# Distance attention with eight-row heads, one sequence per array half, and the mask added after the scores

**Profiler page.** How to read it: one execution, slowest core, us unless ns; L and a number is a source line. 1 busy time by engine, 2 the same in 40 slices (tenths; PEclk the granted TensorE clock), 3 DMA queues, 4 the chain that set the end, 5 groups by cost and what they waited for, 6 DMA issues and landing times. The chain is left out here.

```text
span 3278.0 us, 69180 instructions
## 1 busy us (share of the span) xinstructions
PE 3045.7 (93%) x23314; PEld 2465.9 (75%) x23378; DVE 2641.6 (81%) x9063; ACT 1909.0 (58%) x4229; POOL 354.0 (11%) x476
## 2 busy tenths in 40 slices
PE   5999999999999999999999997589999999899997
PEld 4788888888788888888888875467777777777775
DVE  3788888888888888888888876389988888888885
ACT  1465655665665565565565565256666666666664
POOL 1011111011011111111111111001111111111110
PEclk9999999999999999999999986589999999999998
DMA  2000000000000000000000000100000000000000
GB/s 83 9 8 8 9 7 8 9 9 6 9 9 6 9 9 6 9 9 6 9 9 6 6 1 0 35 5 11 14 13 11 12 13 11 12 11 12 11 13 17
DMA packets 51660, 37.64 MB, mean 11 GB/s; under 512 B 23430, under 2 KB 50119, under 8 KB 51208
## 3 DMA queue, kind: packets, MB, share of 16 engines
q1 hardware_dynamic: 51336, 33.63, 3.9%
HBM read 29.41 MB, written 4.19 MB: 10 GB/s over the span
## 5 line engine op out<-in xcount | busy, mean ns | idle before, releaser
L357 POOL TENSOR_TENSOR ta_Dd<-ta_Dd,ta_rT 128x512 f32<-128x512 f32 (+1 forms) x128 | 185.3, 1469 | 677.2 <-DVE ta_Dd L469 677.2
L733 PE MATMUL psum<-ta_cin,ta_w 128*128 128x384 f32 x640 | 220.4, 490 | 10.7 <-DVE ta_cin L403 10.2
L453 DVE TENSOR_TENSOR_SCAN ta_R<-ta_cont,ta_E 128x1536 f32<-128x1536 f32 x64 | 214.4, 3350 | 0.3 <-ACT ta_E L605 0.3
L812 PE MATMUL psum<-ta_KT,ta_QT 128*64 128x256 f32 (+1 forms) x1024 | 182.4, 499 | 0.0
L1375 PE MATMUL psum<-ly_tokT,ly_w 128*128 128x256 f32 x512 | 132.9, 405 | 51.7 <-DVE ly_OR L1067 51.7
L754 PE MATMUL psum<-ta_cin,ta_w 128*128 128x256 f32 x640 | 179.4, 435 | 0.0
L733 PEld LDWEIGHTS psum<-ta_cin,ta_w 128*128 128x128 f32 x640 | 116.6, 190 | 82.0 <-issue 12.2
L396 DVE TENSOR_REDUCE ta_mx<-ta_Ss 128x8 f32<-128x512 f32 (+1 forms) x128 | 115.8, 947 | 53.8 <-ACT ta_Ss L565 53.8
L784 PEld LDWEIGHTS psum<-ta_cin,ta_w 128*128 128x128 f32 x1280 | 155.2, 193 | 3.4
L784 PE MATMUL psum<-ta_cin,ta_w 128*128 128x128 f32 x1280 | 155.4, 276 | 0.0
L798 PEld LDWEIGHTS psum<-ta_cin,ta_w 128*128 128x128 f32 x1280 | 153.0, 191 | 3.2
(11 more groups left out here) (293 smaller groups left out, 8202.6 us busy)
## 6 DMA issues: line engine op xcount, KB each, us to landing
ta_xin<-in_x_dram SPq DMA_DIRECT2D x64, 192.0 KB, 2.5
ly_wsel<-in_r_wr_dram SPq DMA_DIRECT2D x64, 129.0 KB, 2.1
out_dram<-ly_fin SPq DMA_DIRECT2D x128, 32.0 KB, 2.0
ta_w<-in_w_dram SPq DMA_DIRECT2D x1, 1280.0 KB
ta_w<-in_w_dram SPq DMA_DIRECT2D x1, 960.0 KB
ta_posg<-in_c_pos_dram SPq DMA_DIRECT2D x1, 768.0 KB
ta_cont<-in_c_cont_dram SPq DMA_DIRECT2D x1, 768.0 KB
ta_w<-in_w_dram SPq DMA_DIRECT2D x1, 640.0 KB
```

What stands on the lines that cost most here:

```text
L357: i = pool.tensor_tensor(e, e, spread(rT[:, (par - 4) % 2, 8 * k:8 * k + 8], n), ALU.mult)
L453: dve.tensor_tensor_scan(R[:, 0:SA][:, ::-1], cont[:, ::-1], E1[:, ::-1], 0.0, ALU.mult, ALU.add).then_inc(s["scanned"], 1)
L733: i = pe.matmul(c1, w1[:, kh * 3 + 1], cin1[:, par % 2, 0:3, :, kh:kh + J], start=kh == 0, stop=False)
L812: i = pe.matmul(S[64 * g:64 * g + 64, base:base + 4 * n], QT[:, f, T * g + HALF * k:T * g + HALF * k + HALF], KT[:, f, :, T * g:T * g + n] ...
```

**Old kernel.**

- time, median of 3 runs: 3,285.11 us (3,276.07 to 3,290.09)
- the profiled execution's own time: 3,279.78 us
- its span, first to last instruction: 3,278.0 us
- TensorE matmul busy (PE): 3,045.7 us, 93%
- TensorE weight load busy (PEld): 2,465.9 us, 75%
- VectorE busy (DVE): 2,641.6 us, 81%
- ScalarE busy (ACT): 1,909.0 us, 58%
- GpSimd busy (POOL): 354.0 us, 11%
- mean granted TensorE clock: 0.944

**Computes.**

```python
hid = layernorm(low + sqrt_beta**2 * (x - low) + x)     # low: causal 5-tap convolution of x
q, k, v = proj(q_w, q_b), proj(k_w, k_b), proj(v_w, v_b)
scores = einsum('bhqd,bhkd->bhqk', q, k) / sqrt(dk)
mask = tril(ones((s, s), bool))
p_ = softmax(where(mask, scores, -1e32)) * mask
dist = sqrt(clip((p_.sum(-1, keepdims=True) - cumsum(p_)) * pos, 0))
effect = clip(exp(dist * -softplus(gammas)), 1e-5, 1e5)
p = softmax(where(mask, scores * effect, -1e32))        # first row set to 0
out = einsum('bhqk,bhkd->bhqd', p, v) @ out_w.T + out_b
```

**Change tried.** Each of Q and K is now projected with 64 output partitions per sequence, the second sequence into partitions 64 to 127, so a head has eight partitions. ScalarE copies K eight times, each time scaled by a column `hm` that is 1 on the partitions of one head (of either sequence) and 0 elsewhere, so that a score product with 64 contraction rows picks out one head in each stretch of columns. Sequence `g` uses the rows and the output columns `64 g` to `64 g + 63` of the array. The six score products (three banks, two sequences) open the banks and the masks are added behind them; the mask of the second half is only added where it can be nonzero, keys 64 to 127.

All engines' bodies also get a new order: several pieces act on a pair one body later (`live(0)` becomes `live(1)` for the first convolution's eviction and its norm, `live(1)` becomes `live(2)` for the third convolution, and so on), the score eviction moves from the start of body `t + 1` to the end of body `t`, and five of VectorE's six carrier copies (`carry()`) become waits on a semaphore that is already set.

```diff
-    QT = sb("QT", [128, 2, 2 * T])
-    KT = sb("KT", [128, 2, 4, 2 * T])
+    QT = sb("QT", [128, T])
+    KT = sb("KT", [128, H0, T])
+    hm = sb("hm", [128, H0])
...
# VectorE, five of six places
-                    carry()
+                    dve.wait_ge(ready, 1)
...
# ScalarE
-                    for n in range(4):
-                        r = slice(32 * n, 32 * n + 32)
-                        i = act.activation(KT[r, :, n], S0[r, 0:512].rearrange("p (s n) -> p s n", s=2), ACT.Copy)
+                    for h in range(H0):
+                        i = act.activation(KT[:, h], S0[:, 0:T], ACT.Copy, scale=hm[:, h:h + 1])
                     i.then_inc(s["KT"], 1)
...
-                    act.activation(QT[:].rearrange("p s n -> p (s n)"), S1, ACT.Copy).then_inc(s["QT"], 1)
+                    act.activation(QT[:], S1[:, 0:T], ACT.Copy).then_inc(s["QT"], 1)
...
# TensorE
-                    for k in range(2):
-                        i = pe.matmul(S0[:, 256 * k:256 * k + 256], waug[:, 256 + 128 * k:384 + 128 * k], hT[:].rearrange("p g n -> p (g n)"), start=True, stop=True)
+                    for g in range(2):
+                        i = pe.matmul(S0[64 * g:64 * g + 64, 0:T], waug[:, 64:128], hT[:, g], start=True, stop=True)
                     i.then_inc(s["k_done"], 1)
...
-                    for k in range(2):
-                        i = pe.matmul(S1[:, 256 * k:256 * k + 256], waug[:, 128 * k:128 * k + 128], hT[:].rearrange("p g n -> p (g n)"), start=True, stop=True)
+                    for g in range(2):
+                        i = pe.matmul(S1[64 * g:64 * g + 64, 0:T], waug[:, 0:64], hT[:, g], start=True, stop=True)
                     i.then_inc(s["q_done"], 1)
...
-                    pe.matmul(S0, identb[:], maskl[:], start=True, stop=False, skip_group_check=True)
+                    for bank, k, h0, n in ((S0, 0, 0, HALF), (S1, 1, 0, T), (S2, 1, 4, T)):
+                        for g in range(2):
+                            r = slice(64 * g, 64 * g + 64)
+                            pe.matmul(bank[r], QT[r, HALF * k:HALF * k + HALF], KT[r, h0:h0 + 512 // n, 0:n], start=True, stop=False, skip_group_check=True)
+                    pe.matmul(S0, identb[:], maskl[:], start=False, stop=True, skip_group_check=True)
                     for b in (S1, S2):
-                        pe.matmul(b, identb[:], maskh[:], start=True, stop=False, skip_group_check=True)
-                    for f in range(2):
-                        for k, base, n in ((0, 4 * HALF * f, HALF), (1, SL + 4 * T * f, T)):
-                            for g in range(2):
-                                i = pe.matmul(S[64 * g:64 * g + 64, base:base + 4 * n], QT[:, f, T * g + HALF * k:T * g + HALF * k + HALF],
-                                              KT[:, f, :, T * g:T * g + n], start=False, stop=True, skip_group_check=True)
+                        i = pe.matmul(b.rearrange("p (h n) -> p h n", h=4)[:, :, HALF:T], identb[:], maskh[:].rearrange("p (h n) -> p h n", h=4), start=False, stop=True, skip_group_check=True)
                     i.then_inc(s["s_done"], 1)
```

More of the change, by code:

```diff
@@ L329, in _ @@
                 pe.wait_ge(loaded, 16 * len(consts))
[L330 to L331 removed]
+                pe.matmul(X[0:65, 0:192], lnb_sel[:], wraw[0:64], start=True, stop=True).then_inc(fold_mm, 1)
                 pe.wait_ge(fold, 1)
@@ L410, in body @@
                     i.then_inc(s["x1"], 1)
-                if live(2):
[L412 to L415, removed]
+                if live(3):
+                    after(dve, s["rstd4"], t - 2)
+                    after(dve, s["x_turned"], t - 3)
+                    for k in range(2):
+                        i = dve.tensor_scalar(xh[:, k, 0:D], hcur[:, (par - 3) % 2, k], amv[:, (par - 3) % 2, k, 0:1], arstd[:, (par - 3) % 2, k:k + 1], ALU.subtract, ALU.mult)
+                    i.then_inc(s["xh"], 1)
@@ L470, in body @@
                 if live(2):
-                    after(dve, s["h_tok"], t - 1)
-                    for k in range(2):
[L473 to L476, removed]
-                    for k in range(2):
[L478 to L484, removed]
+                    after(dve, s["var3"], t - 1)
+                    after(dve, s["rstd3"], t - 1)
+                    after(dve, s["res_turned"], t - 3)
+                    for g in range(2):
+                        i = dve.tensor_scalar(resn[:, (par - 2) % 2, g], y3[:, (par - 2) % 2, g].rearrange("p h j -> p (h j)"), mv[:, 3, (par - 2) % 2, g, 0:1], rstd[:, 3, (par - 2) % 2, g:g + 1],
+                                              ALU.subtract, ALU.mult)
+                    i.then_inc(s["normed3"], 1)
                 if live(7):
@@ L521, in body @@
                 if live(5):
+                    after(dve, s["s2"], t - 4)
+                    for k, e in enumerate(parts(Dd[:, (par - 5) % 2])):
+                        i = dve.tensor_reduce(mx[:, (par - 5) % 2, 1, 8 * k:8 * k + 8], e, AX_X, ALU.max)
+                    i.then_inc(s["max2"], 1)
+                if live(0):
+                    after(dve, s["var0"], t + 1)
+                    for g in range(2):
+                        i = dve.scalar_tensor_tensor(out=s0[:, :, g], in0=xin[:, par % 2].rearrange("p g (j w) -> p w g j", w=3)[:, :, g], scalar=mv[:, 0, par % 2, g, 0:1],
+                                                     in1=ln0[:, 0], op0=ALU.subtract, op1=ALU.mult)
+                    i.then_inc(s["scaled0"], 1)
+                if live(5):
                     after(dve, s["max2"], t - 4)
@@ L540, in body @@
-                if live(1):
-                    after(dve, s["act3"], t)
-                    for g in range(2):
-                        i = dve.bn_stats(stats[:, 3, g], y3[:, (par - 1) % 2, g])
-                    i.then_inc(s["stats3"], 1)
-                    after(dve, s["stats3"], t)
-                    carry()
-                    for g in range(2):
-                        i = dve.bn_aggr(mv[:, 3, (par - 1) % 2, g], stats[:, 3, g])
-                    i.then_inc(s["var3"], 1)
+                if live(0):
+                    after(dve, s["scaled0"], t + 1)
+                    after(dve, s["rstd0"], t + 1)
+                    after(dve, s["conv1"], t - 1)
+                    for g in range(2):
+                        i = dve.scalar_tensor_tensor(out=cin1[:, par % 2, :, g, 2:2 + J], in0=s0[:, :, g], scalar=rstd[:, 0, par % 2, g:g + 1],
+                                                     in1=ln0[:, 1], op0=ALU.mult, op1=ALU.add)
+                    i.then_inc(s["normed0"], 1)
@@ new lines, in body @@
+                if live(2):
+                    after(dve, s["projected"], t - 1)
+                    after(dve, s["h_kept"], t - 3)
+                    dve.tensor_tensor(hcur[:, (par - 2) % 2], pO[:, 0:128].rearrange("p (s d) -> p s d", s=2),
+                                      bias_out[:].unsqueeze(1).to_broadcast([128, 2, D]), ALU.add).then_inc(s["h_tok"], 1)
+                if live(1):
+                    after(dve, s["act2"], t)
+                    for g in range(2):
+                        i = dve.bn_stats(stats[:, 2, g], y2[:, (par - 1) % 2, :, g])
+                    i.then_inc(s["stats2"], 1)
+                    dve.wait_ge(ready, 1)
+                    after(dve, s['stats2'], t)
+                    for g in range(2):
+                        i = dve.bn_aggr(mv[:, 2, (par - 1) % 2, g], stats[:, 2, g])
+                    i.then_inc(s["var2"], 1)
@@ new lines, in body @@
+                if live(2):
+                    after(dve, s["h_tok"], t - 1)
+                    for k in range(2):
+                        i = dve.bn_stats(ast[:, k], hcur[:, (par - 2) % 2, k])
+                    i.then_inc(s["stats4"], 1)
+                    dve.wait_ge(ready, 1)
+                    after(dve, s["stats4"], t - 1)
+                    for k in range(2):
+                        i = dve.bn_aggr(amv[:, (par - 2) % 2, k], ast[:, k])
+                    i.then_inc(s["var4"], 1)
@@ L556, in body @@
             def body(t, par, live):
+                if live(3):
+                    after(act, s["var4"], t - 2)
+                    act.activation(alnv[:, 0:2], amv[:, (par - 3) % 2, 0:2, 1], ACT.Ln, bias=EPS).then_inc(s["ln4"], 1)
+                    after(act, s["ln4"], t - 2)
+                    act.activation(arstd[:, (par - 3) % 2, 0:2], alnv[:, 0:2], ACT.Exp, scale=-0.5).then_inc(s["rstd4"], 1)
+                if live(5):
+                    after(act, s["ln_d"], t - 4)
+                    act.activation(Dd[:, (par - 5) % 2], Dd[:, (par - 5) % 2], ACT.Exp, scale=0.5).then_inc(s["exp_d"], 1)
@@ new lines, in body @@
+                if live(2):
+                    after(act, s["var2"], t - 1)
+                    act.activation(lnv[:, 2], mv[:, 2, (par - 2) % 2, :, 1], ACT.Ln, bias=EPS).then_inc(s["ln2"], 1)
+                    after(act, s["ln2"], t - 1)
```

(120 more changed lines are left out.)

345 lines of the change are left out of this document (106 added, 239 removed).

**Estimate beforehand.** The prediction took TensorE to bound the attention stage. Projections (1.1 to 1.75 us), masks (0.3) and scores (0 to 0.2) save 1.85 us per pair, 118 us over 64 pairs, giving 3,170 us, range 3,125 to 3,225.

**Outcome.** New time over old: 0.9722, so faster.

The kernel after takes 3,189.57 us (median; 3,182.23 to 3,197.45) against 3,280.59 us of the kernel before in the same runs: a ratio of 0.9722, 95% interval 0.9684 to 0.9759, or 91 us less (79 to 104).

What follows compares the result with a forecast made beforehand.

Steps and rivals of the forecast that it cites:

- TensorE sets the pace in the attention stage: Attention stage: TensorE was busy 1,583 of 1,600 us, VectorE 1,343, ScalarE 956; one pair of sequences takes 29.74 us.
- The price of the new projections: K and Q projections: each streams 512 columns instead of 1,024 and costs 0.23 to 0.56 us on TensorE.
- The saving of both: K and Q projections, before 1.13 and 1.08 us: together they save 1.1 to 1.75 us per pair.
- The masks and scores: Attention scores: three mask products lose a third of their columns, saving 0.3 us; 12 score instructions instead of 16, 0 to 0.2.
- The sum of 1.4 to 2.2 us per pair, 1.85 likely: TensorE's attention work: savings of projections, masks and scores added together, per pair of sequences.
- the 118 us: Whole attention stage: the likely saving of 1.85 us per pair over 64 pairs.
- between 3,125 and 3,225 us: Whole kernel: the forecast range of the time, with 3,170 us predicted and a chance of 0.88 of being faster.
- VectorE gets 0.77 us shorter: VectorE's body: it loses five carrier copies of 154 ns per pair, and its work still fits under 27.9 us.
- the new order changes little: All engine bodies: the new order moves some waits, for which the prediction allowed little.
- The strongest way to a slower kernel: ScalarE's eight K copies, uncovered before the scores at 583 ns each: 2.33 us more per pair, 3,316 us; slower had chance 0.07.

**Why the prediction was right, and where a step missed.**

The main cause of the gain is TensorE's shorter stream for the attention's products. With these products alone, in the old order of the bodies, the kernel took 0.9755 of the time before (0.9730 to 0.9780), as much as the whole change (0.9722, and 0.9734 when repeated). With the old products in the new order it took 1.0096. So the new order is not what made it faster; it made the old products slower. Below, a body is the time from one pair of sequences to the next on TensorE, and an undisturbed body one without a fall of the granted clock and away from the loop's end.

- **That TensorE sets the pace in the attention stage** was right. It was busy 1,583 of 1,600 us, and the stage's shortening by 1.27 us per pair of sequences, times 64, is 81 of the 82 us by which the profiled spans differ. The second stage kept its length.
- **The price of the new projections**, 0.23 to 0.56 us each, was right: from start to start K took 0.37 us, and Q 0.28 if V's products, which run mixed with it, kept their 0.86 of before (together 1.14). The saving of both, 1.24 us, lies in the forecast 1.1 to 1.75 but in its lower half, because the old projections were over-priced. The prediction took them at the durations in their rows, 1.13 and 1.08 us; of each, 0.16 us overlaps the next product, and they held TensorE for 0.97 and 0.92 us.
- **The masks and scores**, 0.3 and 0 to 0.2 us, were right at the lower end: 3.48 became 3.17 us, all of it in the masks (0.75 to 0.44). Placing the two sequences in opposite corners of the array gave the scores nothing (2.73 us before and after), because the kernel before already ran two products at a time in the two column halves: two instructions of 512 columns side by side hold TensorE for 0.43 us before and after, with 128 contraction rows or 64. The Trainium skill's TensorEngine Tiling (Array Packing), section Key Properties, says that tiles work independently and in parallel; the trace agrees for pairs, and both kernels have two tiles in use.
- **The sum of 1.4 to 2.2 us per pair, 1.85 likely, and with it the 118 us, was too large.** The products saved 1.55 us, but an undisturbed body became only 0.91 us shorter, from 29.74 to 28.83. Two terms were missing. First, narrow products among full ones: the K projection now uses half the columns of the array, and the groups next to such products grew, the output projection behind it from 0.39 to 0.50 us, the half convolution in front of it and the one behind another narrow group by 0.1 us each; these and smaller ones make 0.35 us. Less than half of that belongs to the new order alone: the second of these half convolutions came to stand behind the attention's 64-column convolution, and took 2.33 us there with the old products too, while its other half, between full-array products, took 2.23. The Trainium skill's TensorEngine Tiling (Array Packing), section Key Properties, also says that a change of the tiling mode drains TensorE. The traces agree in that a group grew by 0.05 to 0.11 us for a change next to it; that a drain is the cause is not shown. Second, a wait of 0.29 us for VectorE in front of a convolution.
- **That 3,189.57 us still lies between 3,125 and 3,225 us** is in part luck. The undisturbed body alone, 64 times 0.91 us, is an estimated 58 us, which from 3,285 us would have ended near 3,227. The mean body became 1.27 us shorter, still less than the 1.4 of the sum's low end. The other 0.36 us came from two things that the prediction had nothing for: fewer falls of the clock (14 of 48 bodies to 11 of 49, about 0.11 us per body) and a cheaper loop's end (every fourth body 0.9 to 1.4 us longer before, 0.5 to 0.8 us after, when no fall lay in it).
- **That VectorE gets 0.77 us shorter** failed, and with it that VectorE would not matter: its work still fitted into a body, but TensorE waited for it. The five small copies left, but its busy time rose from 25.6 to 26.6 us per body. In the new order two of its instructions, 128 columns and 16 columns wide, fell beside GpSimd's two products and were held until those ended: 1.07 instead of 0.34 us and 1.33 instead of 0.24 us. It is the order that does this: with the old products in the new order the two took as long, with the new products in the old order 0.34 and 0.24 us. The Trainium skill's SBUF — State Buffer, section Who interferes with whom, describes such an exclusive lock between VectorE and GpSimd; the trace agrees, with the 16-column product ending 0.03 us after GpSimd's. With the normalisation of the tokenizer's result moved ahead of GpSimd's products, and the second softmax maximum moved behind their release, the first was not held, the second took 0.82 us, and TensorE's wait was gone. The undisturbed body lost 0.29 us, but the time did not (0.9735 against 0.9734 of the kernel before).
- **That the new order changes little** held only for the sum of all. It costs 0.96% with the old products; with the new ones it is neutral within the intervals (0.9722 and 0.9734 against 0.9755): its undisturbed body is 0.35 us longer than that of the new products in the old order, and fewer falls of the clock (about 0.17 us per body) and a cheaper loop's end (about 0.2) give that back.
- **The strongest way to a slower kernel**, eight K copies of 583 ns uncovered before the scores, did not come: they take 382 ns each and overlap, 2.17 us of ScalarE's busy time per body for all eight (111.1 us in 51 bodies), and TensorE waited 0.8 us in the whole run for the Q copy behind them.

Between the undisturbed body and the mean stand, besides the loop's end, falls of TensorE's granted clock to half, 1.2 GHz. The prediction had none in its sum. In the kernel before they came in 14 of 48 bodies and cost 1.7 us each, most of them in a half convolution behind the short products with V; in the kernel after in 11 of 49. The kernel after in two profiles, the new products in the old order, and the kernel after without the wait for VectorE had, in this order, undisturbed bodies of 28.83, 28.83, 28.48 and 28.54 us and falls in 22, 20, 33 and 40% of the bodies, and their means were 29.24, 29.18, 29.26 and 29.20 us. Why the kernels with the shorter undisturbed bodies met more falls was not settled. For the kernel without the wait the matmuls' starts show that the falls gave back what it won: ten more falls in 50 bodies, 1.66 us each, are 0.33 us per body.

**What to carry to other kernels.**

Where TensorE is full, count its columns and its changes of tile shape: halving the streamed columns of two projections saved 1.24 of the 1.55 us per body that the new products saved, and each switch between half-array and full products took 0.05 to 0.11 us back. Price a product by the distance from its start to the next one's start, not by its duration, which overlaps its neighbour's (1.13 us of duration held TensorE for 0.97). Two column halves in flight are already the double rate (two instructions of 512 columns in 0.43 us, where full-array ones of 256 columns start 0.22 us apart); 64 contraction rows instead of 128 added nothing to that here. Before hunting a wait of 0.3 us on TensorE, look at the granted clock: here the body without the wait lost the same to a lower clock (28.54 us undisturbed, 29.20 in the mean, against 28.83 and 29.18), so judge by the mean of all bodies, not by the best one.

**What was not expected of the hardware.**

- A VectorE product of 16 columns took 1.33 us instead of 0.24 when GpSimd's product of 1,024 columns had begun before it, and 0.82 us when it came half a microsecond later; each time it ended 0.03 us after GpSimd's. A 128-column normalisation took 1.07 instead of 0.34 us. Reductions and reciprocals in the same place were not held (a reciprocal from PSUM took 0.25 us there in both kernels; the 1,024-column maximum took 1.21 us beside GpSimd in the kernel before, and 1.21 us without it in the kernel after).
- With the normalisation moved behind the attention's, a TensorE wait of 1.4 us in each body was followed by a fall of the granted clock in every second one: ten instructions then took 3.64 instead of 2.34 us.
- Removing TensorE's wait of 0.29 us in front of convolution 1 doubled the bodies with a fall, 10 to 20 of 50, and left the time at 0.9735 of the kernel before, against 0.9734.
- The same loop boundary cost about 2 us with the old products in the new order (22.4 us of TensorE's idle time in 11 loop ends) and a body there was 0.5 to 0.8 us longer in the kernel after and 0.05 to 0.15 us in the one with the normalisation moved ahead; what causes it was not tried.
